# Four heads' source scores and maxima issued earlier in a graph-attention kernel, an output bias kept in one tile, one head's sums read inside a mixing chunk

## The chip, the cores and the metric

One core of one Trainium2 chip runs the whole program in one launch. The metric is the time of the program on the device in microseconds (us), for the kernel before the median of three runs. TensorE is called PE here, VectorE DVE, ScalarE ACT, GpSimd POOL and SyncE SP, as in the profile.

## The reference, cut to what matters

Three blocks over N = 625 nodes with 768 features: a graph attention network of three layers with four heads each (twelve heads in all, numbered 0 to 11 below), a mixing block with twelve heads of its own on the same input, and a block of attention and two chosen experts. The change touches only the first two.

```python
h = (x @ W).reshape(N, H, C)                      # H = 4, C = 192, three layers
as_n = (h * a_src).sum(-1)
ad_n = (h * a_dst).sum(-1)
e = jax.nn.leaky_relu(as_n[src] + ad_n[dst], NEG_SLOPE)
m = jax.ops.segment_max(e, dst, num_segments=N)
p = jnp.exp(e - m[dst])
s = jax.ops.segment_sum(p, dst, num_segments=N)
alpha = p / (s[dst] + 1e-16)
out = jax.ops.segment_sum(alpha[:, :, None] * h[src], dst, num_segments=N)
...
node_emb = jnp.concatenate(xs, axis=1)            # relu of the three layers
return jax.nn.relu(node_emb @ W_out + b_out)
```

The mixing block computes per feature of q, k and v the norms over the nodes, and from them one factor per feature: `y = v * k * q * k` times that factor, then `y @ w_proj + b_proj`.

## The kernel before, in words

The graph is turned into a dense matrix of edge counts, `count` (625 x 625, in five tiles of 125 nodes), and a mask that is 0 where there is an edge and very negative elsewhere. Since the leaky ReLU is monotonic, the maximum over a node's sources is taken over the source scores alone: `head_max(j)` (lines 1404 to 1423) adds the mask to head j's row of source scores, broadcast over the partitions, and keeps the maximum, five DVE instructions for the five tiles (line 1413). After every fourth head four small operations (lines 1419 to 1423) make `mz`, the two rows of shifts per head of a layer.

`as_row` holds the broadcast row of scores in two buffers, for even and odd heads; `load_as_row(j)` on POOL (line 686) fills one and first waits until the maxima of head j - 2 are done. `store_mz(layer)` (line 719) writes the transposed `mz` to DRAM, waits for it to land, and `load_rows(j)` (line 693) reads two rows of it back, broadcast, for the softmax of head j.

The softmax of one head is five tiles. For each, ACT takes a ReLU (line 1126), DVE a minimum (line 1394), ACT the exponential (line 1133) and DVE the product with the counts (line 1403), which PE multiplies with the head's features (`agg`, line 915, into PSUM banks 4 to 6, 25 products a head, written as 50 in the trace). DVE then adds up what is needed for the denominator and takes the reciprocal (lines 1606 and 1608), ACT scales the head into `g_tm` (line 1242), PE transposes pairs of heads (`gT`, line 854), ACT and DVE split the result into `f_hi` and `f_lo` (lines 1153, 1155, 1437), and the output products `wo` follow, added into `gacc` by DVE (line 1615). `gacc` starts as the output bias, loaded by POOL into each of its five tiles (line 748).

The mixing block is cut in six chunks f of 128 features, each in three parts: q, k and v (`("mix", f, part)`, PE line 831). ACT takes q and k out of PSUM with their sums (lines 1226, 1227), POOL works out the factors (`mix_factors(f)`, lines 704 to 710), and DVE handles part 2 (lines 1593 to 1602): `t_fm` reads v from PSUM and so frees its banks, then `k_fm`, `t_fm`, `y_hi` and `y_lo`. POOL stores both halves of y (`store_y`, line 715). Weights come by SP into `w_raw`, and ACT and DVE split them into `w_hi` (line 1107) and `w_lo` (line 1332).

The order is written by hand: one list of steps, `STEPS`, made by `plan()`, which every engine walks through; each engine's program does its part of each step in this order. Banks of PSUM are given out by the same list. `SOFT` puts the softmax of a head between the `agg` steps. Three tables hang further work on steps: `MAX_AFTER` names the step after which DVE takes a head's maxima, `AS_ROW_AT`, `MIX_AT` and `Y_AT` name the head in POOL's last loop at which a load, the factors or a store go out. Around the change the steps are: chunks 0 and 1, `mzT` 0, chunk 2, `agg` 0, parts 0 and 1 of chunk 3, `agg` 1, part 2 of chunk 3, three `gT`, `mzT` 1, `agg` 2, and so on, later part 2 of chunk 4 and then `agg` 7.

## Time and profile before

| | |
|---|---|
| runs | 1310.39 us median (1310.27 to 1315.21, three runs) |
| profiled execution | 1310.8 us, its span 1309.0 us |
| PE busy | 1194.7 us, 91% of the span |
| weight loads of PE | 1154.3 us, 88% |
| DVE busy | 752.9 us, 58% |
| ACT busy | 494.7 us, 38% |
| POOL busy | 163.5 us, 12% |
| granted clock of PE, mean | 0.969 of full |

How to read it: the span is the profiled execution from its first to its last instruction, and the time of the run has 1.8 us more around it. Busy time is a sum over stages with different limits; what a change in one stage is worth is read from the waits of that stage. The brackets at the end of a row in a timeline give the engine's idle time before the instruction and what released it. An instruction's line is that of the kernel before. Of two instructions that follow each other without a gap the next starts up to 0.1 us before the end that is written for the first.

### The profile page before, as it was taken

To read this page: it belongs to the slowest core of one execution; us is meant where nothing else is said; L and a number is where in the kernel's file an instruction comes from. 1 tells how busy PE (TensorE), PEld (TensorE's weight loads), DVE (VectorE), ACT (ScalarE), POOL (GpSimd) and SP (SyncE) were. 2 spreads that over 40 slices of the span, in tenths; PEclk is the share of its full clock that TensorE was granted. 3 is DMA by queue.
4 is the path that set the end of the run, shared out by engine and by line. 5 is a ranking of instruction groups with operands and counts; after the bars stand their busy time and mean duration, and the time that the engine had idled before them with its cause. 6 is when DMAs were issued, how large, how long until landed. Compare 5 with 4: busy or idle time off the path is not lost.

```text
span 1309.0 us, 20276 instructions
## 1 busy us (share of the span) xinstructions
PE 1194.7 (91%) x7761; PEld 1154.3 (88%) x7761; DVE 752.9 (58%) x1650; ACT 494.7 (38%) x764; POOL 163.5 (12%) x218
## 2 busy tenths in 40 slices
PE   4999989994999899997999859999999999999995
PEld 3777778994999899997999859999999999999995
DVE  6799975887677746466332367723662266236623
ACT  3422213264745645313113136612661265126400
POOL 3012222632221110234001100000000000000000
PEclk9999989997999899998999979999999999999998
DMA  7122344565523521661214133222222322222201
GB/s 180 54 82 79 112 96 124 159 176 126 133 60 100 138 63 53 230 158 37 73 37 146 45 85 95 64 84 74 73 73 73 86 73 74 84 63 75 83 13 59
DMA packets 137299, 120.85 MB, mean 92 GB/s; under 512 B 12019, under 2 KB 127607, under 8 KB 137202
## 3 DMA queue, kind: packets, MB, share of 16 engines
q1 hardware_dynamic: 120622, 77.05, 21.0%
q0 software_dynamic: 16384, 42.28, 12.1%
q8 instruction: 68, 1.11, 0.3%
q14 instruction: 29, 0.24, 0.1%
q10 hardware_dynamic: 196, 0.17, 0.1%
HBM read 105.77 MB, written 13.57 MB: 91 GB/s over the span
## 4 chain that ended last, share of the span: by engine, by line
issue 44%; PE 34%; DVE 12%; ACT 4%; DMA 3%; POOL 2%; DVEq 1%; ACTq 0%; POOLq 0%; SPq 0%
PE ps L842 17%; PE ps L831 8%; PE ps L915 6%; DVE junk L1413 2%; DVE w_lo L1332 1%; DMA as_row<-as_scr 1%; DVE oh_s L1452 1%; DVE prob L1394 1%; PE ps L949 1%; DVE oh_d L1453 1%; DVE stats L1356 1%; PE ps L854 1%; DVE prob L1403 1%; DMA a_bc<-in_L_gnn_a_dst_dram 1%; DVE junk L1578 1%
## 5 line engine op out<-in xcount | busy, mean ns | idle before, releaser
L831 PE MATMUL ps<-f_hi,w_hi 128*128 128x314 f32 x1008 | 247.4, 315 | 20.2 <-DVE w_lo L1332 10.0
L831 PE MATMUL ps<-f_lo,w_hi 128*128 128x314 f32 x1008 | 243.0, 311 | 0.0
L831 PE MATMUL ps<-f_hi,w_lo 128*128 128x314 f32 x1008 | 242.9, 311 | 0.0
L1332 DVE TENSOR_TENSOR w_lo<-w_raw,w_hi 128x768 fp32r<-128x768 f32 x186 | 178.5, 985 | 39.1 <-ACT w_hi L1107 38.8
L831 PEld LDWEIGHTS ps<-f_hi,w_hi 128*128 128x128 f32 x1008 | 175.4, 193 | 24.8 <-issue 20.9
L842 PE MATMUL ps<-w_hi,f_hi 128*125 128x384 f32 x540 | 187.1, 346 | 1.8 <-DVE f_lo L1437 0.9
L842 PE MATMUL ps<-w_lo,f_hi 128*125 128x384 f32 x540 | 183.4, 340 | 0.0
L842 PE MATMUL ps<-w_hi,f_lo 128*125 128x384 f32 x540 | 183.3, 339 | 0.0
L831 PEld LDWEIGHTS ps<-f_lo,w_hi 128*128 128x128 f32 x1008 | 175.1, 193 | 0.0
L831 PEld LDWEIGHTS ps<-f_hi,w_lo 128*128 128x128 f32 x1008 | 174.6, 192 | 0.0
L1284 ACT ACTIVATE w_hi<-w_raw 128x768 fp32r<-128x768 f32 x90 | 73.6, 840 | 167.5 <-PE ps L831 167.5
L831 PE MATMUL ps<-hid_hi,w_lo 128*128 128x314 f32 x576 | 130.9, 308 | 0.0
L831 PE MATMUL ps<-hid_hi,w_hi 128*128 128x314 f32 x576 | 130.8, 308 | 0.0
L831 PE MATMUL ps<-hid_lo,w_hi 128*128 128x314 f32 x576 | 130.7, 308 | 0.0
L1766 DVE SCALAR_TENSOR_TENSOR z_fm<-ps,gate_col,z_fm 128x626 f32<-128x626 f32 x24 | 20.9, 870 | 167.3 <-PE ps L831 167.3
L1107 ACT ACTIVATE w_hi<-w_raw 128x768 fp32r<-128x768 f32 x96 | 77.0, 839 | 101.4 <-PE ps L842 59.3
L842 PEld LDWEIGHTS ps<-w_hi,f_hi 128*125 128x125 f32 x540 | 101.1, 187 | 8.2 <-issue 6.6
L915 PE MATMUL ps<-h_tm,prob 125*125 125x193 f32 x600 | 105.0, 337 | 0.0
L915 PEld LDWEIGHTS ps<-h_tm,prob 125*125 125x125 f32 x600 | 103.3, 196 | 0.2
L842 PEld LDWEIGHTS ps<-w_lo,f_hi 128*125 128x125 f32 x540 | 101.2, 187 | 0.0
L842 PEld LDWEIGHTS ps<-w_hi,f_lo 128*125 128x125 f32 x540 | 100.9, 187 | 0.0
L831 PEld LDWEIGHTS ps<-hid_hi,w_hi 128*128 128x128 f32 x576 | 96.8, 190 | 0.0
(228 smaller groups left out, 1546.6 us busy)
## 6 DMA issues: line engine op xcount, KB each, us to landing
w_raw<-in_L_ffn_fc_w_dram SPq DMA_DIRECT2D x48, 384.0 KB, 3.7
w_raw<-in_L_ffn_proj_w_dram SPq DMA_DIRECT2D x48, 384.0 KB, 3.4
w_raw<-in_L_ffn_W_w_dram SPq DMA_DIRECT2D x24, 384.0 KB, 3.5
rows<-mz_scr POOLq DMA_DIRECT2D x24, 312.5 KB, 5.0
w_raw<-in_L_gnn_W_dram SPq DMA_DIRECT2D x18, 384.0 KB, 4.7
w_raw<-in_L_mix_w_qkv_dram SPq DMA_DIRECT2D x18, 384.0 KB, 5.9
w_raw<-in_L_gnn_W_out_dram SPq DMA_DIRECT2D x18, 384.0 KB, 4.9
h_scr<-h_st POOLq DMA_DIRECT2D x30, 188.5 KB, 5.2
```

The source lines that it names most:

```text
L831: ins = pe.matmul(ps[:, b + o:b + o + HT], w, x[:, k, c0:c0 + HT], start=(k == 0 and i == 0), stop=(k == nk - 1 and i == 2))
L842: ins = pe.matmul(ps[0:TT, b:b + 384], x, w, start=(k == 0 and i == 0), stop=(k == KC - 1 and i == 2))
L854: ins = pe.transpose(ps[0:m, b + 12 + TT * t:b + 12 + TT * t + TT], src(t), ident[0:TT, 0:TT])
L915: ins = pe.matmul(ps[0:TT, AGG + 256 * d:AGG + 256 * d + GC + 1], prob[:, i, TT * d:TT * d + TT], h_tm[:, j % 2, i, :], start=(i == 0 and ...
L949: ins = pe.matmul(ps[64 * d:64 * d + WIN[d], b + c0:b + c0 + w], oh_d[:, o + d, 0:WIN[d]], oh_s[:, o + d, c0:c0 + w], start=(c == 0 and i ...
L1107: act.activation(w_hi[:, n % RING, :], w_raw[:, n % RAW, :], ACT.Copy).then_inc(w_hi_ready, 1)
L1284: act.activation(w_hi[:, k % RING, :], w_raw[:, k % RAW, :], ACT.Copy).then_inc(w_hi_ready, 1)
L1332: return dve.tensor_tensor(w_lo[:, n_slot, :], w_raw[:, n_raw, :], w_hi[:, n_slot, :].bitcast(F32), ALU.subtract)
L1356: ins = dve.bn_stats(stats[0:TT, 2 * t + g, :], src[:, t, 384 * g:384 * g + 384])
L1394: dve.scalar_tensor_tensor(out=prob[:, i, :], in0=rows[0:TT, j % 2, 1, :], scalar=n_as02[:, i, j:j + 1], in1=prob[:, i, :], op0=ALU.add, o ...
L1413: dve.tensor_tensor_reduce(out=junk[:, (NT * j + d) % 2, :], in0=mask[:, d, :], in1=as_row[0:TT, j % 2, :], scale=1.0, scalar=NEG, op0=ALU ...
L1766: dve.scalar_tensor_tensor(out=v, in0=halves(1024 * p), scalar=gate_col[:, bass.ds(it, 1)], in1=v, op0=ALU.mult, op1=ALU.add).then_inc(fre ...
```

## The change

The maxima of heads 4 to 7 are taken at earlier steps. The loads of their rows of source scores are issued earlier by POOL. One load brings the output bias to the last tile of `gacc`; the first output products add that tile and write their own. And DVE reads head 7's sums inside part 2 of chunk 4, between `t_fm` and `k_fm`, where it did so after the whole part. PE's and ACT's lists of instructions are the same in both kernels.

```diff
-             ("mix", 2, 0): (4,), ("mix", 3, 0): (5,), ("mix", 3, 1): (6,), ("agg", 1): (7,),
+             ("mzT", 0): (4, 5), ("mix", 2, 0): (6,), ("mix", 3, 0): (7,),
...
-AS_ROW_AT = {1: (7,), 2: (8, 9), 4: (10, 11)}
+AS_ROW_AT = {2: (8, 9), 4: (10, 11)}
+SUMS_FIRST = {(4, 2): 7}
...
             store_y(0)
+            load_as_row(4)
             mix_factors(1)
+            load_as_row(5)
             store_mz(0)
             load_rows(0)
             load_rows(1)
-            load_as_row(4)
-            load_as_row(5)
             store_y(1)
+            load_as_row(6)
+            load_as_row(7)
             mix_factors(2)
-            load_as_row(6)
             store_y(2)
             pool.wait_ge(hs_summed, 2 * NT * L)
-            for t in range(NT):
-                pool.dma_start(gacc[:, t, :], a["L0_gnn_b_out"].rearrange("(a n) -> a n", a=1).to_broadcast([TT, D])).then_inc(gacc_set, 16)
+            pool.dma_start(gacc[:, NT - 1, :], a["L0_gnn_b_out"].rearrange("(a n) -> a n", a=1).to_broadcast([TT, D])).then_inc(gacc_set, 16)
...
+            def head_sums(j):
+
+                dve.wait_ge(p_used, NT * (j + 1))
+                chain.link(dve.tensor_scalar(den[:, :], ps[0:TT, AGG:AGG + 256 * NT].rearrange("p (d c) -> p d c", d=NT)[:, :, GC],
+                                             1e-16, None, ALU.add))
+                dve.reciprocal(rden[:, :], den[:, :]).then_inc(rden_ready, 1)
...
                         free(dve.scalar_tensor_tensor(out=two(t_fm[:, :]), in0=two(k_fm[:, :]), scalar=mix_r[:, 1:2],
                                                       in1=halves(b), op0=ALU.mult, op1=ALU.mult), job)
+                        if (f, part) in SUMS_FIRST:
+                            head_sums(SUMS_FIRST[f, part])
...
                 elif name == "agg":
-                    j = args[0]
...
+                    if args[0] not in SUMS_FIRST.values():
+                        head_sums(args[0])
                 elif name == "wo":
...
                     if layer == 0:
-                        dve.wait_ge(gacc_set, 16 * NT)
-                    free(dve.tensor_tensor(gacc[:, t, c], gacc[:, t, c], ps[0:TT, b:b + 384], ALU.add), job)
+                        dve.wait_ge(gacc_set, 16)
+                    free(dve.tensor_tensor(gacc[:, t, c], gacc[:, t if layer else NT - 1, c], ps[0:TT, b:b + 384], ALU.add), job)
```

How it moves the instructions is seen in the order of the built programs. Their names: `junk,mx<-mask,as_row` with the `mx` behind it is one reduction of a head's maxima, `prob<-rows` the softmax minimum, `prob<-prob,count` the product with the counts, `den` and `rden` a head's sums and their reciprocal.

On DVE, behind chunk 1 and ahead of head 0's softmax, there stood before:

```order
L1602 TENSOR_TENSOR y_lo<-t_fm,y_hi 128x626
L1394 SCALAR_TENSOR_TENSOR prob<-rows,n_as_69,prob 125x625 x2
L1403 SCALAR_TENSOR_TENSOR prob<-prob,count 125x625
L1332 TENSOR_TENSOR w_lo<-w_raw,w_hi 128x768
L1413 ISA junk,mx<-mask,as_row 125x625
L1413 ISA mx 125x1
```

and now, in the changed kernel's line numbers:

```order
L1612 TENSOR_TENSOR y_lo<-t_fm,y_hi 128x626
L1414 ISA junk,mx<-mask,as_row 125x625
L1414 ISA mx 125x1
...
L1395 SCALAR_TENSOR_TENSOR prob<-rows,n_as_69,prob 125x625 x2
L1404 SCALAR_TENSOR_TENSOR prob<-prob,count 125x625
L1333 TENSOR_TENSOR w_lo<-w_raw,w_hi 128x768
```

The pair of rows of one reduction stands ten times there now, for heads 4 and 5; behind the `w_lo`, where head 4's five were, come head 6's five.

On DVE, around `agg` 1 and up to part 2 of chunk 3, there stood before (head 7's five reductions behind `rden`, and head 6's five ahead of the first row):

```order
L1394 SCALAR_TENSOR_TENSOR prob<-rows,n_as_69,prob 125x625
L1606 TENSOR_SCALAR den<-ps 125x5
L1608 RECIPROCAL rden<-den 125x5
L1413 ISA junk,mx<-mask,as_row 125x625
L1413 ISA mx 125x1
...
L1423 SCALAR_TENSOR_TENSOR mz<-asd,m_tmp 125x5x4
L1394 SCALAR_TENSOR_TENSOR prob<-rows,n_as_69,prob 125x625
L1403 SCALAR_TENSOR_TENSOR prob<-prob,count 125x625
L1332 TENSOR_TENSOR w_lo<-w_raw,w_hi 128x768
L1593 SCALAR_TENSOR_TENSOR t_fm<-k_fm,mix_r,ps 128x626
```

and now:

```order
L1424 SCALAR_TENSOR_TENSOR mz<-asd,m_tmp 125x5x4
L1333 TENSOR_TENSOR w_lo<-w_raw,w_hi 128x768
L1395 SCALAR_TENSOR_TENSOR prob<-rows,n_as_69,prob 125x625
L1460 TENSOR_SCALAR den<-ps 125x5
L1462 RECIPROCAL rden<-den 125x5
L1395 SCALAR_TENSOR_TENSOR prob<-rows,n_as_69,prob 125x625
L1404 SCALAR_TENSOR_TENSOR prob<-prob,count 125x625
L1333 TENSOR_TENSOR w_lo<-w_raw,w_hi 128x768
L1601 SCALAR_TENSOR_TENSOR t_fm<-k_fm,mix_r,ps 128x626
```

Head 7's reductions now stand ahead of the first of these rows, where head 5's were, and none is left between `rden` and `t_fm`.

On POOL, between the factors of chunks 1 and 2, there stood before:

```order
L715 DMA y_scr<-y_lo 128x626
L704 TENSOR_TENSOR mix_r<-mix_sum,neg_half 128x2
...
L710 TENSOR_TENSOR mix_c<-mix_t 128x1
L719 DMA mz_scr<-row_t 8x625
L693 DMA rows<-mz_scr 128x625 x4
L686 DMA as_row<-as_scr 128x625 x2
L715 DMA y_scr<-y_hi 128x626
```

and now:

```order
L716 DMA y_scr<-y_lo 128x626
L687 DMA as_row<-as_scr 128x625
L705 TENSOR_TENSOR mix_r<-mix_sum,neg_half 128x2
...
L711 TENSOR_TENSOR mix_c<-mix_t 128x1
L687 DMA as_row<-as_scr 128x625
L720 DMA mz_scr<-row_t 8x625
L694 DMA rows<-mz_scr 128x625 x4
L716 DMA y_scr<-y_hi 128x626
```

Heads 4 and 5's loads stand ahead of the `mz` store now, one on each side of the factors, and heads 6 and 7's behind the `y` pair; the single load of head 7 in POOL's last loop, behind the factors of chunk 3, is gone.

## Rows read from the trace of the kernel before

**Rows 1.** Waits of PE, 300 to 450 us: total, times, longest
```profile
PE ps L854 <- DVE t_fm L1593: 13.9, 1, 13.9
```

**Rows 2.** Timeline, PE: start, us, instruction, [idle before, releaser]
```profile
273.19 8.34 PE L915 MATMUL ps<-h_tm,prob 125*125 125x193 f32 x50
...
320.80 2.35 PE L854 MATMUL ps<-ident,g_tm 125*128 125x125 f32 x10 [13.90 <-DVE t_fm L1593]
...
327.00 9.95 PE L915 MATMUL ps<-h_tm,prob 125*125 125x193 f32 x50
```

**Rows 3.** Timeline, DVE, around the stall
```profile
294.11 0.96 DVE L1332 TENSOR_TENSOR w_lo<-w_raw,w_hi 128x768 fp32r<-128x768 f32 x1
294.99 0.80 DVE L1413 CUSTOM_DVE_ANT_0 junk<-mask,as_row 125x625 bf16<-125x625 bf16 x1
...
303.17 0.86 DVE L1394 SCALAR_TENSOR_TENSOR prob<-rows,n_as,prob 125x625 f32<-125x625 f32 x1
...
304.13 0.19 DVE L1608 RECIPROCAL rden<-den 125x5 f32<-125x5 f32 x1
313.13 0.81 DVE L1413 CUSTOM_DVE_ANT_0 junk<-mask,as_row 125x625 bf16<-125x625 bf16 x1 [8.80 <-DMA as_row<-as_scr]
...
317.52 0.86 DVE L1394 SCALAR_TENSOR_TENSOR prob<-rows,n_as,prob 125x625 f32<-125x625 f32 x1
...
319.88 0.86 DVE L1593 SCALAR_TENSOR_TENSOR t_fm<-k_fm,mix_r,ps 128x626 f32<-128x626 f32 x1
```

**Rows 4.** Chain that ended last: start, us, what
```profile
254.36 3.10 DMA mz_scr<-row_t
...
303.23 9.88 DMA as_row<-as_scr
```

**Rows 5.** Timeline, DVE, around head 7's sums
```profile
434.79 0.86 DVE L1593 SCALAR_TENSOR_TENSOR t_fm<-k_fm,mix_r,ps 128x626 f32<-128x626 f32 x1
...
438.56 0.86 DVE L1394 SCALAR_TENSOR_TENSOR prob<-rows,n_as,prob 125x625 f32<-125x625 f32 x1
...
439.53 0.19 DVE L1608 RECIPROCAL rden<-den 125x5 f32<-125x5 f32 x1
442.16 0.87 DVE L1394 SCALAR_TENSOR_TENSOR prob<-rows,n_as,prob 125x625 f32<-125x625 f32 x1 [2.44 <-ACT prob L1126]
```

**Rows 6.** Timeline, DVE, start of head 0's softmax
```profile
263.96 1.65 DVE L1394 SCALAR_TENSOR_TENSOR prob<-rows,n_as,prob 125x625 f32<-125x625 f32 x2 [6.37 <-ACT prob L1126]
...
267.24 0.81 DVE L1413 CUSTOM_DVE_ANT_0 junk<-mask,as_row 125x625 bf16<-125x625 bf16 x1
```

**Rows 7.** Timeline, POOL, 248 to 288 us
```profile
248.60 0.82 POOL L704 TENSOR_TENSOR mix_r<-mix_sum,neg_half 128x2 f32<-128x2 f32 x1 [4.42 <-ACT ps L1227]
...
257.75 2.18 POOL L693 DMA_DIRECT2D rows<-mz_scr  x4 [2.76 <-DMA mz_scr<-row_t]
...
274.82 0.72 POOL L704 TENSOR_TENSOR mix_r<-mix_sum,neg_half 128x2 f32<-128x2 f32 x1 [12.78 <-ACT ps L1227]
...
285.27 2.65 POOL L748 DMA_DIRECT2D gacc<-in_L_gnn_b_out_dram  x5
```

**Rows 8.** DMA issues, 245 to 262 us: KB each, median us to landing
```profile
as_row<-as_scr POOLq DMA_DIRECT2D x2, 312.5 KB, 6.9
```

**Rows 9.** Timeline, ACT, start of head 2's softmax
```profile
301.57 0.82 ACT L1126 ACTIVATE prob<-rows,n_as 125x625 f32<-125x625 f32 x1 [3.79 <-DMA rows<-mz_scr]
```

**Rows 10.** Timeline, PE, heads 7 and 8
```profile
427.49 8.34 PE L915 MATMUL ps<-h_tm,prob 125*125 125x193 f32 x50
...
446.33 1.30 PE L854 MATMUL ps<-ident,g_tm 125*128 125x125 f32 x5 [4.03 <-ACT ps L1227]
...
449.42 10.18 PE L915 MATMUL ps<-h_tm,prob 125*125 125x193 f32 x50
```

**Rows 11.** Timeline, ACT, start of head 8's softmax
```profile
442.00 0.74 ACT L1133 ACTIVATE prob<-prob 125x625 f32<-125x625 f32 x1
```

**Rows 12.** Windows: busy us of PE, PEld, DVE, ACT, POOL, PEclk, DMA share, GB/s
```profile
310.00:313.00 3.00, 0.00 (x0) 0.00 (x0) 0.00 (x0) 0.00 (x0) 0.00 (x0) 0.50 0.43 106
```

More of the change, by code:

```diff
@@ L1603, in _ @@
                 elif name == "agg":
-                    j = args[0]
-                    dve.wait_ge(p_used, NT * (j + 1))
-                    chain.link(dve.tensor_scalar(den[:, :], ps[0:TT, AGG:AGG + 256 * NT].rearrange("p (d c) -> p d c", d=NT)[:, :, GC],
-                                                 1e-16, None, ALU.add))
-                    dve.reciprocal(rden[:, :], den[:, :]).then_inc(rden_ready, 1)
+                    if args[0] not in SUMS_FIRST.values():
+                        head_sums(args[0])
                 elif name == "wo":
```

## The prediction, made before the changed kernel ran

> **What bounds the kernel now.** I read the list of TensorE's (PE's) waits first, then the timelines of PE, VectorE (DVE) and GpSimd (POOL) around the longest of them, then the chain that ended last. PE is the engine that sets the end for most of the span, so a wait of PE is time on the path. Its longest wait between 300 and 450 us stands alone: 13.9 us, once, for the DVE instruction of line 1593 [rows 1]. The timeline places it: ten transposes of `gT` start at 320.80, after PE stood from 306.9 [rows 2]. The reader is to see what DVE did meanwhile [rows 3]: at 304.13 it took the reciprocal for head 1, then stood 8.80 us for the load of `as_row` for head 7, did head 7's maxima, one softmax pair and one `w_lo`, and only at 319.88 the `t_fm` of chunk 3 that frees the PSUM banks PE asks for. The chain of waits shows that load as its longest link there, 9.88 us from its issue at 303.23 [rows 4]. So this place is bound by one transfer and the DVE work queued behind it, not by arithmetic.
>
> **Heads 4 to 7's maxima moved (the main term).** Nothing is removed: 20 reductions stay 20. What matters is what still stands between DVE's `w_lo` at 294.11 and `t_fm`.
> Before, that was fifteen reductions and the wait. Now it is: the `w_lo`, 0.88 us (294.11 to 294.99); head 7's five reductions with the four small operations behind them, 4.39 (313.13 to 317.52); a second `w_lo`, 0.88. That ends at 300.26. Then the first softmax operation of head 2 with the sum and reciprocal of head 1, 1.15 (303.17 to 304.32): 301.41 [rows 3]. From the end of a reciprocal to the next softmax operation DVE idles 2.44 us while ScalarE (ACT) scales the head, as behind head 7 [rows 5]: 303.85. From that operation's start to the end of `t_fm` took 3.22 us (317.52 to 320.74) [rows 3]: 307.1. Against 320.74 that is 13.7 us earlier (320.74 - 307.07), before what the early work costs.
>
> **What the early maxima cost.** Heads 4 and 5 now stand straight behind chunk 1's `y_lo`, where DVE was idle for 6.37 us, from 257.6 until the softmax of head 0 at 263.96 [rows 6]. Ten reductions are 7.3 us (the first five, with the small ones, took the 4.39 above, 3.66 without) and end at 264.9: 0.9 late by themselves.
> On POOL two loads of `as_row` are moved ahead of `store_mz(0)`: head 4's falls in the 4.42 us gap before `mix_factors(1)` [rows 7], and costs nothing there; head 5's goes out just before the `mz` store, whose issue at 254.36 waited for ACT anyway. But both lie ahead of the store on the queue. The store took 3.10 us [rows 4]; head 0's `rows` are loaded from what it wrote, so head 0 starts after it. No row shows that store behind an `as_row` load. If it is not held up, the cost is 0; if it lands only with head 5's load, which takes 6.9 us in this stretch [rows 8] from about 253.7, it is 3.1 (260.6 against 257.46). I take 1.2, nearer the low end, because head 4's load has had some 7 us by then. Head 0's softmax then starts at 265.2, not 263.96, and the 0.9 is hidden in this.
> Head 6's load goes out behind four `rows` and two `y` transfers. The first of them was issued at 257.75 and the five of the bias took 0.53 each [rows 7]: 257.75 + 1.2 + 6 x 0.53 = 262.1, and with 6.9 us lands at 269.1 or so. DVE would be ready for it at 268.4 (265.2 + 3.28, the old distance from 263.96 to 267.24 [rows 6]). So it starts 1.9 us later than head 4's maxima stood there before. The other ends: 0.9, if neither store nor load is late, and 6.8, if the store costs 3.1 and the load the 9.9 us that head 7's took [rows 4] (262.1 + 1.9 + 9.9 = 273.9, 6.7 behind 267.24).
> The softmax of head 0 continues behind that on the same engine, and DVE and ACT, which wait for each other, pass the whole 1.9 from head to head up to `t_fm`. PE, which began head 0 at 273.19 [rows 2], takes over the 1.2 of its start, and whether a microsecond more falls to it there changes nothing as long as it reaches its next stop before `t_fm`. **The main term is 13.7 - 1.9 = 11.8 us**, between 6.9 and 12.8. PE still stalls for `t_fm`, 0.8 us or somewhat more, since its own work there ends at 306.9 + 1.2 and `t_fm` at 309.0.
>
> The Trainium skill, "DMA: Bandwidth & Descriptors", Anatomy of one DMA, gives about 2.0 us plus bytes over 436 GB/s for such a load, an estimate of 2.7 us for 312.5 KB. By that head 6's load would be there in time and the main term would be 12.5 us. The trace disagrees, with 6.9 and 9.88 us [rows 4, 8].
>
> **Bias in one tile.** POOL issues one 375 KB load instead of five, 2.1 of 2.65 us of issue less [rows 7], and 1500 KB less go ahead of head 2's `rows`. Those landed at 301.57, after ACT had waited 3.79 us [rows 9]. In my sum DVE wants ACT's product of them, 0.8 us of work, at 300.26 + 1.9 = 302.2, so even as late as they were they cost 0.2 us; with the smaller load they are early. **0 for this edit**: its cover is that delay of 1.9, and without the edit the stall would return by 0.2 us, or more as the queue slips. The first output products now read the last tile and write their own: the same operand shapes.
>
> **Head 7's sums inside chunk 4.** Head 7's products end on PE at 427.49 + 8.34 = 435.83 [rows 10]; DVE's `t_fm` ends at 435.65 [rows 5]. So the wait added there is 0.2 us, and behind it stand `k_fm` to `y_lo` and the softmax, each 0.6 us later. The reciprocal ends at 436.26, not 439.72. ACT scales the head at once, but its exponential of head 8's first tile, at 442.00 [rows 11], needs DVE's softmax operation of 438.56 [rows 5], now done at 440.0 (438.56 + 0.86 + 0.6). So ACT runs 1.9 us earlier, and PE, which waited 4.03 us for ACT until 446.33 [rows 10], goes on 1.9 earlier, at 444.4. **1.9 us**, between 0 (something else ends last) and 3.5 (the whole lead of the reciprocal).
>
> **Clock.** The granted clock was 0.50 at 310 to 313 [rows 12], the lower of its two levels (1.2 GHz), after PE had stood from 306.9 on. Head 2's products took 9.95 us at it, head 0's 8.34 at the full one [rows 2]: 1.6 us. The short transposes and the waits for ACT between 320.8 and 327.0 stay, so I count on the same slow start: 0, at most 1.6 gained there and 1.8 at head 8 (10.18 against 8.34 [rows 2, 10]), or 1.6 lost where a new gap opens.
>
> **Sum:** 11.8 + 1.9 = 13.7 us. Everything behind is started by events, not by times, and moves up. The profiled execution took 1310.8 us (span 1309.0): 1297.1. It lies 0.4 above the median of the runs, 1310.39, so I predict **1296.7 us**. A measurement of this kernel can tell about 0.5%, 6.6 us, from no change.
>
> **The rivals.**
> A. *The wait moves instead of going.* Head 6's load (or the `mz` store) is late by the far end: 6.8 us of DVE delay, main term 6.9, total 8.8: 1301.6. For it: the DMA engines are busy with `rows`, `y` and weights at once. Against: most loads landed sooner. 12%.
> B. *The clock stays up.* If PE's remaining gap is short enough, head 2's products and perhaps head 8's run at the full clock: 1.6 to 3.4 us more, 1293.3 to 1295.1. For it: the long stop that preceded the fall is gone. Against: PE's transposes with waits between them remain. 15%. The Trainium skill, "TensorE: Matmul & The Clock Gate", Why this matters for your kernels, asks for a flow of matmuls without long gaps, which speaks for B; by its section PE-mode transpose, transposes do not count as activity for the gate, which speaks for my 0.
> C. *The gain is capped by another releaser at the same place.* PE's next banks could wait for ACT's `relu_t`, or DVE's `t_fm` for POOL's `mix_c`, so that only half the stall goes: 6 to 7 us gained, about 1304, no measurable difference. Against: POOL issued `as_row` at 303.23 [rows 4], and that stood behind `mix_factors(3)`, so `mix_c` was there some 5 us before the new start of `t_fm`, 308.1. 4%.
> D. *Slower.* POOL issues head 7's load ahead of `mix_factors(2)`, and it waits there for head 5's maxima. If head 5's load is late, POOL stands, `mix_c` is late, and `t_fm` of chunk 2 and then PE's banks with it. It decides once those maxima end after 274.8, where `mix_factors(2)` began [rows 7], 9.9 us later than in my sum. It costs as much as it exceeds that, and the 9.9 also come off the main term; to end 6.6 us slower DVE would have to be over 20 us late: a load of some 25 us, about 1317. The longest of these loads took 9.88 [rows 4]. 1%.
> My forecast itself, within 3 us: 68%.
>
> **How the numbers follow.** The range leaves out D, C and the outer part of A: high 1301.5 is A. Low 1292 is the largest main term, 12.8, with 2.7 for head 7's sums (midway between value and end) and the clock of B, 3.4: 18.9, from 1310.4, rounded to half a microsecond up. Faster by over 0.5% (below 1303.8) hold the forecast, A and B: 0.95; C gives 0.04 for no difference, D 0.01.
>
> **What would show it.** Right: PE's wait for `t_fm` of chunk 3 is under 3 us; DVE waits for `as_row` no more than 1 us, at head 6; head 0's softmax starts 1 to 2 us later than 263.96 and DVE is never idle for 6 us before it; PE's wait of 4.03 us near 446 is about 2 us; head 2's products still take near 9.9. Wrong: a wait of over 3 us for `as_row` or `rows` between 257 and 275, or a PE wait of over 4 us for DVE or POOL between 280 and 315. If the total is right with these reversed, the reasons are wrong.

## The result, and the profile after

The changed kernel took **1301.4 us** (median of 4 runs, 1300.96 to 1304.66), the kernel before beside it 1311.27 (median of 4, 1310.27 to 1315.21). The ratio is 0.9925, with a 95% interval of 0.9898 to 0.9951: 9.9 us faster, where the prediction had 13.7. The time lies 4.7 us above the 1296.7 of the forecast, outside the 3 us that it gave itself with 68%, and 0.1 us inside the upper end of its range (1301.5).

The profiled execution of the changed kernel is its slowest, 1304.66 us (span 1302.8; the other three had spans of 1299.2 to 1299.9). It also was late before it reached anything that the change touches: DVE's first `t_fm`, of chunk 0, started at 238.89 us before and at 242.60 after. So below, times of different kernels are compared from the start of that instruction, and written "+70.96". In these terms [rows 3] has its `t_fm` of chunk 3 at +80.99 (319.88 - 238.89).

First the list of PE's waits, 300 to 450 us, which answers to [rows 1]. The columns are total, times and longest.

```profile
PE ps L855 <- ACT relu_t L1154: 6.7, 4, 3.9
PE ps L855 <- ACT ps L1228: 4.0, 2, 2.8
...
PE ps L855 <- DVE t_fm L1601: 0.5, 1, 0.5
```

The 13.9 us are gone. What remains of them is 0.49 us, as PE's timeline shows. Its first row is one to keep in mind: at that place PE had waited 0.93 us before. The products of head 1, from 299.88, will matter too: they end at 308.22.

```profile
274.48 0.89 PE L832 MATMUL ps<-f_hi,w_hi 128*128 128x314 f32 x2 [5.29 <-ACT ps L1228]
...
281.23 8.34 PE L916 MATMUL ps<-h_tm,prob 125*125 125x193 f32 x50
...
299.88 8.34 PE L916 MATMUL ps<-h_tm,prob 125*125 125x193 f32 x50
...
314.48 1.29 PE L855 MATMUL ps<-ident,g_tm 125*128 125x125 f32 x10 [0.49 <-DVE t_fm L1601]
319.69 1.20 PE L855 MATMUL ps<-ident,mz 125*8 125x125 f32 x5 [3.92 <-ACT relu_t L1154]
...
406.85 8.34 PE L916 MATMUL ps<-h_tm,prob 125*125 125x193 f32 x50
...
437.11 0.75 PE L855 MATMUL ps<-ident,g_tm 125*128 125x125 f32 x5 [2.76 <-ACT ps L1228]
```

DVE's timeline answers to [rows 3] and [rows 6]. Heads 4 and 5's maxima fill the old gap from 261.29 on, and DVE stands 1.91 us before head 0's softmax and 0.46 us for head 6's load, and nowhere for head 7's.

```profile
261.29 0.81 DVE L1414 CUSTOM_DVE_ANT_0 junk<-mask,as_row 125x625 bf16<-125x625 bf16 x1
...
270.58 1.65 DVE L1395 SCALAR_TENSOR_TENSOR prob<-rows,n_as,prob 125x625 f32<-125x625 f32 x2 [1.91 <-ACT prob L1127]
...
274.39 0.81 DVE L1414 CUSTOM_DVE_ANT_0 junk<-mask,as_row 125x625 bf16<-125x625 bf16 x1 [0.46 <-DMA as_row<-as_scr]
...
287.00 0.87 DVE L1601 SCALAR_TENSOR_TENSOR t_fm<-k_fm,mix_r,ps 128x626 f32<-128x626 f32 x1 [1.01 <-POOL mix_c L711]
...
308.26 0.17 DVE L1460 TENSOR_SCALAR den<-ps 125x5 f32<-125x5 f32 x1
...
313.56 0.87 DVE L1601 SCALAR_TENSOR_TENSOR t_fm<-k_fm,mix_r,ps 128x626 f32<-128x626 f32 x1
```

The chain that ended last runs through head 6's load now, not head 7's (start, us, what). It answers to [rows 4].

```profile
258.29 4.22 DMA mz_scr<-row_t
262.80 2.17 POOL rows L694 x4
264.97 1.06 POOL y_scr L716 x2
266.03 8.33 DMA as_row<-as_scr
274.39 0.81 DVE junk L1414
```

ScalarE's timeline shows why PE waited 5.29 us. Its instructions run in order, and the softmax of head 0, which stood until the rows landed, is ahead of the evacuation that frees PE's banks.

```profile
269.73 1.52 ACT L1127 ACTIVATE prob<-rows,n_as 125x625 f32<-125x625 f32 x2 [11.73 <-DMA rows<-mz_scr]
...
273.64 0.68 ACT L1228 ACTIVATE ps<-ps 128x626 f32<-128x626 f32 x1
```

The windows after that (busy us of PE, PEld, DVE, ACT, POOL, then PEclk, DMA share, GB/s) answer to [rows 12].

```profile
268.00:271.00 3.00, 1.19 (x9) 0.93 (x7) 1.09 (x3) 1.27 (x2) 0.54 (x1) 1.00 0.99 379
271.00:274.00 3.00, 0.00 (x0) 0.00 (x0) 2.92 (x4) 2.73 (x6) 0.00 (x0) 1.00 0.82 279
274.00:277.00 3.00, 2.52 (x10) 2.52 (x10) 2.61 (x7) 2.46 (x5) 0.00 (x0) 0.55 0.46 140
...
319.00:322.00 3.00, 2.31 (x10) 2.00 (x11) 3.00 (x5) 2.97 (x5) 0.00 (x0) 0.50 0.02 5
322.00:325.00 3.00, 3.00 (x11) 3.00 (x10) 2.81 (x4) 2.97 (x5) 0.38 (x1) 0.50 0.00 0
```

PE found the lower clock twice: at 274, after the wait of 5.29 us, and at 319, after the wait of 3.92.

**The ledger**, each time as after minus before from the common point:

| place | before | after | difference |
|---|---|---|---|
| head 0's softmax on DVE | +25.07 | +27.98 | 2.91 later |
| head 6's maxima (before: head 4's) | +28.35 | +31.79 | 3.44 later |
| `t_fm` of chunk 2 | +40.94 | +44.40 | 3.46 later |
| `t_fm` of chunk 3 | +80.99 | +70.96 | 10.03 sooner |
| head 2's products on PE | +88.11 | +78.08 | 10.03 sooner |
| head 7's products | +188.60 | +177.65 | 10.95 sooner |
| head 8's products | +210.53 | +197.60 | 12.93 sooner |
| PE's wait of 0.92 us for `f_lo` | +296.68 | +284.25 | 12.43 sooner |
| end of the span | +1070.11 | +1060.20 | 9.91 sooner |

So at `f_lo` the changed kernel was 12.4 us ahead, and 2.5 of them were not there at the end. The row of PE at 406.85 holds a term that can't be put down to the change: head 6's products ran at the full clock, 8.34 us where they had taken 9.82 before. In two further profiles of this kernel (below) they took 9.65 and 9.66.

### The profile page after: what moved, and what is told of

Read it like the earlier page. It is cut to its first block, busy times and chain, and to the rows that moved or that the text cites. A ratio compares the mean times of both kernels' runs of the same rounds, so it can differ in the third digit from the quotient of the medians.

```text
span 1302.8 us, 20272 instructions
## 1 busy us (share of the span) xinstructions
PE 1199.1 (92%) x7761; PEld 1159.8 (89%) x7761; DVE 751.5 (58%) x1650; ACT 494.8 (38%) x764; POOL 158.2 (12%) x214
## 4 chain that ended last, share of the span: by engine, by line
issue 44%; PE 38%; DVE 10%; ACT 3%; DMA 2%; POOL 1%; DVEq 1%; ACTq 0%; SPq 0%; POOLq 0%
PE ps L843 17%; PE ps L832 10%; PE ps L916 7%; DVE oh_s L1453 1%; DVE junk L1414 1%; PE ps L950 1%; DVE oh_d L1454 1%; DVE w_lo L1333 1%; DVE prob L1395 1%; DVE stats L1357 1%; DMA as_row<-as_scr 1%; PE ps L855 1%; DMA a_bc<-in_L_gnn_a_dst_dram 1%; DVE junk L1586 1%; PE ps L1008 1%
## 5 line engine op out<-in xcount | busy, mean ns | idle before, releaser
L832 PEld LDWEIGHTS ps<-hid_lo,w_hi 128*128 128x128 f32 x576 | 96.8, 190 | 0.0
## 6 DMA issues: line engine op xcount, KB each, us to landing
rows<-mz_scr POOLq DMA_DIRECT2D x24, 312.5 KB, 5.1
```

The costliest lines, as they stand in the source:

```text
L832: ins = pe.matmul(ps[:, b + o:b + o + HT], w, x[:, k, c0:c0 + HT], start=(k == 0 and i == 0), stop=(k == nk - 1 and i == 2))
```

## Experiments

Twelve kernels ran, in three groups. The kernels of a group shared a chip and the runs of the kernel before. They are told in the order in which they settle something. The diffs are cut to the lines that differ in substance.

### The parts: the whole change, and one part at a time

`e0_whole` is the changed kernel itself, once more. The other three take one part alone.

> The changed kernel itself, for a second profile and a narrower interval. Theory: 0.9925 of the time before, 10 us less; its profiled execution then shows the chunk-3 stall of PE at under 1 us and a PE wait of 5 us for ACT near 271, both counted from the same instruction of chunk 0, and reaches the last transposes of the scores block 12 us earlier than before. Rival (the 2.5 us lost behind 700 us belong to the change): the loss is seen again. Clock rival: it is gone or has another size.

`e1_maxima_only` keeps only the earlier maxima and the earlier loads of source scores; five bias loads and the sums' old place are back:

```diff
-             pool.dma_start(gacc[:, NT - 1, :], ...)
+             for t in range(NT):
+                 pool.dma_start(gacc[:, t, :], ...)
- SUMS_FIRST = {(4, 2): 7}
+ SUMS_FIRST = {}
```

> Only the maxima of heads 4 to 7 and their loads are moved; the bias has its five loads and head 7's sums their old place. Theory: the stall of 13.9 us is a wait of DVE for one row load, so this part carries the gain: 8 to 10 us less than before. Head 2's rows now come out of a fuller queue, 1 to 2 us too late for ScalarE, which is what it has less than the whole. Rival (the bias edit made the gain possible): with five bias loads the stall comes back at 5 us or more and less than 5 us are gained.

`e2_bias_only` is the kernel before with one load of the bias (and first output products that add that tile):

```diff
-             for t in range(NT):
-                 pool.dma_start(gacc[:, t, :], ...)
+             pool.dma_start(gacc[:, NT - 1, :], ...)
```

> Only the bias is loaded in one tile. Theory of the prediction (0 for this edit on top of the maxima): alone it still takes 1500 KB out of the queue ahead of head 7's row load, so that load takes 5 us instead of 9.9 from issue to landing, and 4 to 5 us of the stall go: 4 to 5 us less. Rival (the load is slow for another reason, such as the feature load beside it): under 1 us less.

`e3_sums_only` is the kernel before with the sums moved:

```diff
+ SUMS_FIRST = {(4, 2): 7}
...
+                         if (f, part) in SUMS_FIRST:
+                             head_sums(SUMS_FIRST[f, part])
```

> Only head 7's sums are read inside part 2 of chunk 4. Theory: 1.9 us less, PE's wait of 4.0 us for ScalarE near 446 becomes 2.8. Rival (the later products of the chunk cost as much as the sums gain): no change, under 0.5 us.

Measured:

| kernel | median us | ratio to before, 95% | `t_fm` of chunk 3 | stall before it | at `f_lo` |
|---|---|---|---|---|---|
| whole | 1300.3 | 0.9910 (0.9893 to 0.9928) | +72.93 | none over 0.5 | -11.23 |
| maxima only | 1303.37 | 0.9937 (0.9918 to 0.9955) | +71.61 | 1.90 | -11.17 |
| bias only | 1304.56 | 0.9954 (0.9937 to 0.9970) | +74.64 | 7.65 | -7.92 |
| sums only | 1310.37 | 0.9999 (0.9983 to 1.0014) | +82.21 | 15.30 | -1.84 |

The last column is the place of the wait for `f_lo` against +296.68 of before. It holds a term of the clock too: head 6's products took 9.82 us before, 8.34 in the three single parts and 9.65 in the whole. The parts don't add up: by the ratios, the maxima alone are worth 8.2 us and the bias alone 6.0, the whole only 11.8. The bias edit alone shows why. Its DVE waits 2.55 us for head 7's load, where it was 8.80:

```profile
310.80 0.81 DVE L1413 CUSTOM_DVE_ANT_0 junk<-mask,as_row 125x625 bf16<-125x625 bf16 x1 [2.55 <-DMA as_row<-as_scr]
```

and its PE waits 7.65 us for `t_fm`, where it was 13.90:

```profile
318.47 2.35 PE L854 MATMUL ps<-ident,g_tm 125*128 125x125 f32 x10 [7.65 <-DVE t_fm L1600]
```

The two waits fell by the same 6.25 us. Head 7's load had been late by the 1500 KB of bias that stood ahead in the same queue, and the bias edit and the early maxima are two cures for one wait. Whoever prices an edit beside another gets a different number from whoever prices it alone. The expectation for the bias edit alone had 4 to 5 us and a load of 5 us; it was 6.0, and the load took 3.62 us.

The second profile of the whole change came out as expected at `f_lo` (11.23 us ahead), and 2.4 us of that were lost again behind it. But PE's wait for ScalarE was 6.22 us, not 5, and here it cost something. The clock also stayed low longer behind it (pairs of products took 0.73 us until 279.9, and until 277.3 in the first profile). The products of head 1 ended later, and DVE, which needs them for head 1's sums, stood for PE:

```profile
309.41 0.16 DVE L1460 TENSOR_SCALAR den<-ps 125x5 f32<-125x5 f32 x1 [1.50 <-PE ps L916]
```

From `t_fm` of chunk 2 to that of chunk 3 it took 28.08 us here (+44.85 to +72.93), against 26.56 in the changed kernel's first profile.

The sums alone did what was expected at their place (PE's wait 2.76 us instead of 4.03) and showed no gain in the time. In its profile the load of head 7 happened to make DVE wait 10.21 us and not 8.80, which took 1.4 back there; the interval allows up to 2.2 us of gain (0.9983), so this run neither shows nor excludes the 1.9.

### The whole change without one of its parts

`e5_no_bias_edit` is the whole change with five loads of the bias:

```diff
-             pool.dma_start(gacc[:, NT - 1, :], ...)
+             for t in range(NT):
+                 pool.dma_start(gacc[:, t, :], ...)
```

> The whole change, but the output bias loaded into all five tiles as before; only that edit is undone. My prediction priced the edit at 0: then this kernel and the whole change come out within 1 us of each other. The run of the bias edit alone took 6.0 us off, so the rival is that the 1250 KB less in the queue are worth something beside the early maxima too: then head 2's rows come late again (ScalarE waits about 3.5 us for them, as with the maxima alone), the second aggregation starts 0.5 to 1 us later, and the time is 1 to 3 us over the whole change's.

Measured: 1304.89 us, 0.9943 of before (0.9924 to 0.9962). ScalarE waits for head 2's rows again,

```profile
310.36 0.82 ACT L1128 ACTIVATE prob<-rows,n_as 125x625 f32<-125x625 f32 x1 [3.61 <-DMA rows<-mz_scr]
```

and `t_fm` of chunk 3 starts at +72.61, with PE waiting 2.42 us for it. Against the three profiles of the whole change (+70.96, +72.93, +70.32, mean +71.4) that is 1.2 us; at `f_lo` it is 1.1 (-11.36 against a mean of -12.5). These means hold the 1.5 us that `e0` lost to PE. Counted from `t_fm` of chunk 2 to that of chunk 3, the two kernels with the early maxima and five bias loads took 28.41 us (`e5`) and 28.24 (`e1`), and the seven other profiles with the early maxima, all but `e0`, 26.38 to 26.61. So the edit is worth about 1.8 us in this stretch, and the prediction's 0 was too low by about this. The ratios of the whole change were 0.9910, 0.9925 and 0.9909, so the times put it at 2.4 to 4.5 us, with intervals that overlap.

`e7_no_sums_edit` is the whole change with the sums in their old place:

```diff
- SUMS_FIRST = {(4, 2): 7}
+ SUMS_FIRST = {}
```

> The whole change without its last edit: head 7's sums are read after the mixing chunk, as before. My prediction priced the edit at 1.9 us: then this kernel is 1.9 us over the whole change's, and PE's wait for ScalarE near head 8 is 4.0 us and not 2.76. The edit alone showed no gain in the time (0.9999 of before, though the wait fell to 2.76): the rival is that the gain is given back later, and the two kernels agree within 1 us.

Measured: 1303.97 us, 0.9939 (0.9926 to 0.9951), and PE's wait near head 8 is back:

```profile
PE ps L855 <- ACT ps L1228: 4.0, 1, 4.0
```

From head 7's to head 8's products it takes 21.94 us (+177.99 to +199.93), the whole change 19.95 (+177.65 to +197.60): 1.99 us. At `f_lo` it is 1.8 behind (-10.75 against the mean of -12.5). At its place the edit is worth what was forecast. Whether the gain is kept to the end, the times don't settle: the ratios of the whole change are 1.8 to 3.9 us better than this one, with intervals that overlap. `e5` is `e1` with this edit added, and it was no faster (0.9943 and 0.9937).

### What made head 0 late

`e4_loads_ahead` is the kernel before with nothing but the two loads moved; DVE's maxima stay:

```diff
              store_y(0)
+             load_as_row(4)
              mix_factors(1)
+             load_as_row(5)
              store_mz(0)
              load_rows(0)
              load_rows(1)
-             load_as_row(4)
-             load_as_row(5)
```

> The kernel before, with nothing changed but the place of two loads: POOL issues the source scores of head 4 ahead of the mixing factors of layer 1 and those of head 5 ahead of the store of mz; their maxima stay where they were. In the whole change PE waited 5.29 us for ScalarE's evacuation of chunk 2's first part (0.93 us before), because the rows of head 0 landed late. Theory 1: the two early loads alone make the rows late. Then head 0's softmax starts 1.3 to 2.9 us later after the first t_fm than the 25.07 us of before, ScalarE's wait for head 0's rows goes from 9.0 to 10.5-12 us, PE's wait for ScalarE goes to 3-5 us, the stall before chunk 3 (13.90 us, timed by DVE behind head 7's load) shrinks by about as much as DVE's wait for that load (8.80 us) does, since two loads of 312.5 KB are out of the queue's way, by 0 to 3 us, and the time is 0 to 3 us under the kernel before. Theory 2: it is the maxima that DVE takes early which delay head 0. Then ScalarE's wait for the rows stays at 9.0 us, head 0's softmax at 25.1 us and PE's wait for ScalarE under 1.5 us.

Measured: 1312.64 us, 1.0012 (0.9997 to 1.0027), and ScalarE and PE stand as in the whole change:

```profile
265.97 1.52 ACT L1126 ACTIVATE prob<-rows,n_as 125x625 f32<-125x625 f32 x2 [12.08 <-DMA rows<-mz_scr]
```

```profile
270.72 0.89 PE L831 MATMUL ps<-f_hi,w_hi 128*128 128x314 f32 x2 [5.48 <-ACT ps L1227]
```

Head 0's softmax starts on DVE at +28.15, against +25.07. Theory 2, that DVE's early maxima delay head 0, is out: here DVE does none of them and idles 9.40 us. The loads do it, and by themselves they cost a little (+1.64 us at `f_lo`; the time shows no difference). Two parts of the expectation missed: the kernel isn't under the one before, and the stall before chunk 3 fell to 11.17 us while DVE's wait for head 7's load only went to 7.89, since PE was now late itself.

`e6_features_later` is the whole change with the features of both heads, and head 1's rows, behind what is urgent:

```diff
-             load_h(0)
-             load_h(1)
              store_y(0)
...
              load_rows(0)
-             load_rows(1)
-             store_y(1)
+             load_h(0)
              load_as_row(6)
+             store_y(1)
+             load_rows(1)
              load_as_row(7)
+             load_h(1)
```

> The whole change, with POOL's queue in another order: the features h of the first two heads are loaded behind the rows of head 0 and not ahead of the store of mz, and the rows of head 1 after head 6's source scores. If the loads that stand ahead of the store and of head 0's rows are what made these late (ScalarE waited 11.7 us for them against 9.0 before, PE then 5.29 us for ScalarE against 0.93), then the store takes about 3 us again, head 0's softmax starts 26 to 26.5 us after the first t_fm, when DVE has made its own reductions, in place of 28 to 28.9, PE waits for ScalarE 2 us or less, and the time is 2 to 4 us under the whole change's. If instead DVE's reductions set head 0's start, the rows' landing changes nothing: 28 us again, and the same time within 1 us. A third: the features come late for the first aggregation, which then waits for them, and the time is over the whole change's.

Measured: 1301.47 us, 0.9928 (0.9908 to 0.9947), ScalarE's wait 11.38 us, head 0's softmax at +27.44, PE's wait for ScalarE 4.78. None of the first theory's numbers came. The second had the softmax at 28 and the same time, and it had the reason wrong, since DVE still waits 1.41 us for ScalarE there. To move 942 KB of features from ahead of the store to behind head 0's rows changes nothing that can be measured. Head 6's load, issued at +22.69 and so 0.7 us sooner than in the changed kernel, landed no sooner, at +31.85 against +31.76:

```profile
263.15 9.16 DMA as_row<-as_scr
```

`e8_store_first` is the whole change with the store of `mz` issued ahead of head 5's load:

```diff
-             load_as_row(5)
-             store_mz(0)
+             store_mz(0, behind=5)
```

(`behind` issues that load after the store and before the wait for it.)

> The whole change, but POOL issues the store of mz ahead of head 5's source scores and not behind them. The two early loads alone made the rows of head 0 late (12.1 us of waiting on ScalarE in place of 9.0, and 5.48 us on PE in place of 0.93), and the features' place in the queue made no difference. Theory 1: what costs is the load of 312.5 KB straight ahead of the 19.5 KB store in the same queue. Then POOL waits about 3 us for the store and not 4 to 4.5, ScalarE waits 10 to 10.6 us for the rows and not 11.4 to 12.7, PE's wait for ScalarE is 3.5 to 4.5 us and not 4.8 to 6.2, and the time is 0 to 2 us under the whole change's. Theory 2: what costs is that the load moves bytes beside the rows, whatever its place: then the store is quick but the rows take the longer, ScalarE's wait stays at 11.4 us or more, and the time is the same within 1 us.

Measured: 1300.97 us, 0.9902 (0.9883 to 0.9921), ScalarE's wait 11.56 us, PE's wait for it 3.54.

```profile
260.52 4.54 DMA mz_scr<-row_t
268.54 8.31 DMA as_row<-as_scr
```

The store isn't quicker for going first: 4.54 us, where it is 3.10 in [rows 4]. Theory 1 had 3 us here and 10 to 10.6 for ScalarE's wait, and fails by both; that PE's wait of 3.54 us is one that it named proves nothing, as the whole change of the same group waited 3.13 (`e11`, below). What the traces do show is when a store lands: 0.1 to 0.3 us after the last load that was issued ahead of it, in all fourteen profiles, whichever queue that load is in. Before, it is a load of weights by SyncE (issued at 253.41, 3.9 us to landing, so 257.3; the store lands at 257.46). In the changed kernel it is head 5's load (257.50 and 4.8 us, so 262.3; the store at 262.51). In `e8` it is the weights again (259.57 and 5.3 us, so 264.9; the store at 265.06). Putting the store ahead of head 5's load doesn't help, since the load of weights took 5.3 us here and 3.9 before.

In time it is the same as the whole change of its group, as theory 2 had it. But theory 2's words, that the bytes beside the rows cost, are only argued: from the issue of head 0's rows to ScalarE's start, the queue's transfers took 75.3% of the DMA engines' time in the changed kernel (262.8 to 269.8) and 64.5% before (257.75 to 263.15). In the changed kernel the engines were idle in the first microsecond and had a share of 0.91 from 264.0 on. That fits theory 2, and no run here takes the bytes beside the rows away.

### Whether PE's new wait costs anything

`e9_evacuation_first` is the whole change, but on ScalarE chunk 2's first part is evacuated before head 0's softmax is begun:

```diff
-                for part in SOFT[si]:
+                for part in "" if si == FIRST_MIX + 1 else SOFT[si]:
...
                         free(act.activation(v, v, ACT.Square, accum_out=...), job)
+                    if si == FIRST_MIX + 1:
+                        softmax_start()
+                        softmax_start()
+                        softmax_finish()
```

> The whole change, but ScalarE copies and squares chunk 2's first part before it begins head 0's softmax, and not after. Theory: PE's wait for ScalarE (5.29 us) is only ScalarE's order; the products of that part end some 5 us before the rows land. Then that wait is gone (under 0.5 us), PE's clock does not fall there, and PE reaches chunk 3's transposes 3 to 5 us sooner; but DVE's chain (head 0's softmax waits for the rows as before) ends when it did, so PE's wait for t_fm of chunk 3 comes back at 3 to 5 us, and the time is within 1 us of the whole change's. Rival: PE was the later of the two; then t_fm's wait stays under 1 us and the time falls by 3 us or more.

Measured: 1300.3 us, 0.9901 (0.9884 to 0.9918). The wait for ScalarE is gone, and PE waits for DVE instead:

```profile
278.71 3.53 PE L916 MATMUL ps<-h_tm,prob 125*125 125x193 f32 x20 [1.06 <-DVE prob L1408]
283.30 3.53 PE L916 MATMUL ps<-h_tm,prob 125*125 125x193 f32 x20 [1.05 <-DVE prob L1408]
...
313.33 2.10 PE L855 MATMUL ps<-ident,g_tm 125*128 125x125 f32 x10 [2.07 <-DVE t_fm L1605]
```

```profile
274.00:277.00 3.00, 3.00 (x22) 3.00 (x22) 3.00 (x9) 0.00 (x0) 0.00 (x0) 1.00 0.50 136
```

PE's clock stays up at 274 (1.00, against 0.55), and all of that is handed back in three waits, two of 1 us for tiles of head 0 and one of 2.07 for `t_fm`; I had put all of it, 3 to 5 us, on the last. DVE's chain sets the time here, and the 5.29 us of the changed kernel's profile were almost wholly slack that PE spent earlier. They also used the slack up: there the products of head 1 ended at 308.22 and DVE took their sums at 308.26. The 6.22 us of `e0` were more than the slack, and with the slower products behind the wait they brought `t_fm` 1.5 us of delay.

`e10_both` joins the last two edits.

> Both edits together. If DVE's chain is what sets chunk 3's t_fm, then it comes sooner by what the rows land sooner (1 to 2 us), PE waits for it some 2 to 4 us, PE waits for ScalarE nowhere before that, and the time is 1 to 2 us under the whole change's, the best of all. If the bytes beside the rows are what costs, this kernel is the same as the whole change within 1 us.

Measured: 1300.51 us, 0.9909 (0.9892 to 0.9927): PE waits 2.28 us for head 0's tiles and 1.76 for `t_fm`, which starts at +70.93. The rows landed no sooner, so nothing was left to gain.

`e11_whole_again` is the changed kernel a third time, for this group.

> The whole change once more, on the same chip and beside the same runs of the kernel before, so that the other three have their own comparison: 0.991 of before, 0.989 to 0.994, a wait of 4.8 to 6.2 us of PE for ScalarE, and a stall under 1 us before chunk 3.

Measured: 1301.38 us, 0.9909 (0.9892 to 0.9927), and a stall of 0.67 us before chunk 3, as expected. The wait for ScalarE was 3.13 us, not 4.8 to 6.2, so that wait varies by 3 us from execution to execution of the same kernel, and its size in one profile (5.29) is no constant of the change. Neither `e6`, `e8`, `e9` nor `e10` can be told from the whole change; there is no version here that beats it.

## Why the prediction was right in its direction and too high in its gain

**The main term, 11.8 forecast, 10.0 measured.** Its two halves behaved differently.
*What stands between chunk 2 and chunk 3* was right: from `t_fm` of chunk 2 to that of chunk 3 it took 40.05 us before and 26.56 after, 13.5 less; the working gave 13.7.
*What the early work costs* was mis-sized: 1.9 forecast, 3.46 measured at `t_fm` of chunk 2. Two terms of it were too small, and they overlap. The working had head 6's load issued 23.2 us after the common point (262.1), and it was, at +23.43. It had it land in 6.9 us, the figure of [rows 8], and it took 8.33, 1.4 more. But DVE waited only 0.46 us for it: head 0's softmax had started 2.91 us late (next paragraph), so DVE would have come to head 6's maxima 3.0 us late even with a load of 6.9. The load alone makes all of the 1.6 us, head 0's late start alone makes 1.1 of them. In `e0` DVE didn't wait for this load at all, and `t_fm` of chunk 2 was 3.91 us late. The same load took 7.43 us with the maxima alone and 8.28, 8.31 and 9.16 in `e11`, `e8` and `e6`. The value taken lies below all that this place did; the prediction's own far end, 9.88, was just as near to it.

The Trainium skill, "DMA: Bandwidth & Descriptors", Anatomy of one DMA, gives 2.0 us plus bytes over 436 GB/s, an estimate of 2.7 us for this load. The trace disagrees, with 8.33 us.

**The start of head 0, 1.2 later forecast, 2.91 measured.** The store was held up as forecast: the rows were issued 18.86 us after the common point before and 20.20 after, 1.3 later. The step that was not in the working is the rows themselves, 5.4 us from issue to ScalarE's start before, 6.9 after. In the working this start was hidden behind the wait for head 6's load; in the run it set all but 0.46 us of DVE's delay.

**PE's path, held to be free.** "PE takes over the 1.2 of its start" was too little: it lost 4.4 us more to ScalarE, for a reason that the working didn't look at, the order of ScalarE's instructions. In the changed kernel's profile it remained nearly without cost, as `e9` shows by taking the wait away, but with no margin: the working had PE hold up only its own next stop, the one for `t_fm`, and PE's products of head 1 also stand ahead of DVE's sums, and so of `t_fm` itself. In `e0` DVE waited 1.50 us for them, and `t_fm` came that much later.

**Bias, 0 forecast, about 1.8 measured in the traces.** The working took head 2's rows to land at their old time and DVE to need them 1.9 us later. But the rows are issued behind chunk 2's stores, which DVE's delay moves too (at +49.02 before, at +52.19 in `e5`): the lateness travels with the need, and the cover of 1.9 us never was one. The sum for the whole change didn't suffer by it, since with the edit the rows were early, as the working had them; what was wrong is which edit the gain was put down to.

**Head 7's sums, 1.9 forecast,** 1.98 in the changed kernel (from 10.95 sooner at head 7 to 12.93 at head 8) and 1.99 against `e7`. The 0.20 us that DVE waits for PE's products is there as forecast, and so is ScalarE's wait for DVE, as the limit.

**Clock, 0 forecast.** At head 2 that was right: 0.50 granted at 319 to 325, the products slow again, and rival B did not come, though the long stop was gone. Before the fall PE had only done transposes and stood 3.92 us for ScalarE among them. The Trainium skill, "TensorE: Matmul & The Clock Gate", Why this matters for your kernels, asks for a flow of matmuls without long gaps; the trace agrees as far as this gap of 3.92 us is one. My condition for B, the 13.9 us alone, was the wrong one to look at.

**From `f_lo` on, nothing forecast.** The three profiles of the whole change stand 12.4, 11.2 and 13.9 us ahead at `f_lo`, mean 12.5, and 9.9, 8.8 and 14.6 at the end, mean 11.1. From `f_lo` to the end, where no instruction is changed, it took 773.4 us before and 772.6 to 776.4 in the other thirteen profiles. One stretch of it, from the attention scores to the gate, took 88.9, 90.4 or 91.9 us, in steps of 1.5, whatever had been edited, and the profile of before had the shortest, as `e5`, `e7`, `e9` and `e11` did. The gain was 9.9 us and not 13.7, 3.8 short (the other 0.9 between 1296.7 and 1301.4 lies in the median of before, 1311.27 beside the changed kernel and 1310.39 in the runs first shown). Of the 3.8, about 1.2 are missing in the changed part (13.7 - 12.5; without `e0`, which lost 1.5 to PE, it would be 0.6), some 1.4 in the mean of the profiles come from a part that the change doesn't touch, and the rest is the first group's: by their ratios the three groups give 9.8, 11.8 and 11.9 us, mean 11.2, which agrees with the 11.1 of the profiles.

**Rival A gave 1301.6, and the time was 1301.4.** The agreement is chance. A had 6.8 us of delay and 8.8 in all; the delay was 3.4 and the changed part gave 12.4. Of its delay beyond the forecast, 4.9 us, a third was there (1.6), and that came as much from head 0's late start as from head 6's load. (The prediction names 1301.5 as A and as the upper end, while A's own sum is 1301.6.) C and D didn't happen: no other releaser held PE at chunk 3, and `t_fm` of chunk 2 waited 1.01 us for POOL, as before.

**The list of signs.** PE's wait under 3 us, DVE's wait for `as_row` under 1 us and at head 6, no idle of 6 us before head 0, slow products of head 2 and a gain of 2 us near head 8 all came. Head 0's start (1 to 2 us later) did not. PE's wait of 4.03 us near head 8 was to be about 2 and was 2.76: PE itself came there earlier, since a wait of 0.52 us for `g_tm` ahead of it went too. One sign was badly written: "a wait of over 3 us for `rows` between 257 and 275" is fulfilled by ScalarE's 11.73 us, but that wait was 9.04 before, so it could tell nothing.

**What stays open.** The slow store has a near cause: it lands 0.1 to 0.3 us after the last load issued ahead of it (`e8`). The Trainium skill, "DMA: Bandwidth & Descriptors", Queues, rings and completion order, has a DMA's completion signal land only behind every earlier write of the same DMA engine, across its queues; all fourteen traces agree with that here. That the lateness is due to it is not shown, since no run leaves the store without a load ahead. Open is why that last load (weights or source scores) takes 3.9 to 5.7 us with the early loads near it and 3.4 to 3.9 without, and head 0's rows 6.2 to 7.0 in place of 5.4 to 5.6. A rival is left untested, that the DMA engines were full: their share was 1.03 in the first half of the changed kernel's store (258.29 to 260.40) and 0.15 in the second (to 262.51), and before, with the quick store, 0.81 and 0.23. Open too is why the first 239 us, where the programs are all but alike, took 238.7 to 245.6 us, with the shortest in the kernel before and `e4`. Up to 230 us the mean granted clock was 0.98 in those two and 0.96 in `e5` and `e8`, which came at 244.6 and 245.1; nothing here shows what set it.

## What to carry to other kernels

A wait that ends with a transfer can have several cures (earlier issue, fewer bytes ahead in the queue), and they overlap: measure the edit both alone and taken out of the whole, because here the bias load was worth 6.0 us by itself and about 1.8 in the traces beside the other. When a load is moved into a busy stretch, give the longest time to landing that was seen for its kind real weight in the sum, and not only in the range. And before calling an engine's delay free, go through the in-order lists of all engines that release it: ScalarE stood for the rows of one head, and the instruction that frees PE's banks was a few places behind. Then follow the late engine to every wait for it, not only to its own next stop: a wait of 5.29 us was almost free here and one of 6.22 cost 1.5.

## What was not expected of the hardware

- Loads of one size, 312.5 KB, took 7.4 to 9.2 us at one place of nearly the same program, and the one reordering of the queue that was tried made no difference (issued 0.7 us sooner, the load took 9.16 us and landed at the same time).
- The 19.5 KB store took 3.10 us before (2.54 and 2.27 in `e2` and `e3`) and 3.4 to 5.2 us with early loads of 312.5 KB near it, also when one of these was issued behind it (4.54 us). In all fourteen profiles it landed 0.1 to 0.3 us after the last load issued ahead of it.
- PE's granted clock was still 1.00 in the window 271 to 274, in which PE did nothing, and 0.55 in the next, in which it worked again (0.89 and 0.50 in `e0`): what a stop costs shows in the products after it, 0.73 us for a pair of products that otherwise takes 0.45.
